# An eight-core layer stack: the scan's value rows come back from DRAM instead of from TensorE

**Profiler page.** How to read it: one execution, slowest core, us unless ns; L and a number is a source line. 1 busy time by engine, 2 the same in 40 slices (tenths; PEclk the granted TensorE clock), 3 DMA queues, 4 the chain that set the end, 5 groups by cost and what they waited for, 6 DMA issues and landing times.

```text
span 430.7 us, 6982 instructions; the slowest of 8 cores (421.1 to 430.7 us)
## 1 busy us (share of the span) xinstructions
PE 418.1 (97%) x2641; PEld 362.9 (84%) x2641; DVE 237.8 (55%) x479; ACT 209.8 (49%) x476; POOL 143.5 (33%) x124
## 2 busy tenths in 40 slices
PE   9899799999999999999999999999999999998996
PEld 4787589999898888999989889887989888784985
DVE  0131761669575774167967762758562453947342
ACT  1257313333573850433367663548653543765462
POOL 1121352748654265067755253001044211002000
PEclk9999889999999998999999999999999999999699
DMA  6999546641254762551025587434556523225671
GB/s 160 271 279 293 214 136 211 219 146 52 65 158 143 225 196 71 192 220 54 26 73 174 194 260 234 181 122 101 155 171 180 178 99 122 99 84 138 171 246 46
DMA packets 28245, 68.47 MB, mean 159 GB/s; under 512 B 3730, under 2 KB 4914, under 8 KB 25266
## 3 DMA queue, kind: packets, MB, share of 16 engines
q1 hardware_dynamic: 28212, 68.03, 50.6%
HBM read 67.77 MB, written 0.25 MB: 158 GB/s over the span
## 4 chain that ended last, share of the span: by engine, by line
PE 84%; DVE 5%; DMA 4%; SPq 4%; ACT 2%; POOL 1%; issue 1%
PE ps L968 27%; PE ps L911 21%; PE ps L948 11%; PE ps L1074 6%; PE ps L1110 5%; PE ps L1090 5%; DMA wide_raw<-weights 4%; PE ps L1096 2%; PE ps L1061 2%; PE ps L1062 2%; SPq L1603 1%; ACT pick L1136 1%; PE ps L1024 1%; SPq L1614 1%; DVE xn L1383 1%; PE ps L1011 1%
## 5 line engine op out<-in xcount | busy, mean ns | idle before, releaser
L1567 POOL TENSOR_TENSOR kv_lo<-kv_raw,kv_hi 128x512 fp32r<-128x512 f32 x64 | 83.5, 1306 | 173.7 <-ACT kv_hi L1182 173.6
L1182 ACT ACTIVATE kv_hi<-kv_raw 128x512 fp32r<-128x512 f32 x64 | 40.2, 630 | 57.7 <-PE ps L968 41.0
L1342 DVE TENSOR_TENSOR wide_lo<-wide_raw,wide_hi 128x512 fp32r<-128x512 f32 x70 | 48.4, 716 | 21.2 <-ACT wide_hi L1176 21.1
L1176 ACT ACTIVATE wide_hi<-wide_raw 128x512 fp32r<-128x512 f32 x70 | 42.7, 626 | 14.3 <-PE ps L948 8.3
L911 PEld LDWEIGHTS ps<-sx,weights 128*128 128x128 f32 x384 | 46.9, 203 | 2.4 <-DVE sx L1389 2.1
L911 PE MATMUL ps<-sx,weights 128*128 128x112 f32 x384 | 47.4, 286 | 1.3 <-DVE sx L1389 1.3
L968 PE MATMUL ps<-ctx_hi,kv_hi 128*128 128x376 f32 x128 | 46.5, 363 | 0.7 <-DVE ctx_lo L1369 0.7
L968 PE MATMUL ps<-ctx_lo,kv_hi 128*128 128x376 f32 x128 | 42.8, 334 | 0.0
L968 PE MATMUL ps<-ctx_hi,kv_lo 128*128 128x376 f32 x128 | 42.7, 334 | 0.0
L968 PE MATMUL ps<-kv_hi,ctx_hi 128*128 128x512 f32 (+1 forms) x96 | 41.4, 431 | 0.0
L968 PE MATMUL ps<-kv_hi,ctx_lo 128*128 128x512 f32 (+1 forms) x96 | 38.7, 403 | 0.0
(11 more groups left out here) (216 smaller groups left out, 825.2 us busy)
## 6 DMA issues: line engine op xcount, KB each, us to landing
weights<-weights SPq DMA_DIRECT2D x23, 1024.0 KB, 5.5
wide_raw<-weights SPq DMA_DIRECT2D x76, 256.0 KB, 4.0
kv_raw<-kv_weights SPq DMA_DIRECT2D x64, 256.0 KB, 3.2
weights<-weights SPq DMA_DIRECT2D x8, 256.0 KB, 9.3
values<-ctx_tok SPq DMA_DIRECT2D x1, 768.0 KB, 10.0
keys<-ctxT SPq DMA_DIRECT2D x4, 188.0 KB, 9.3
mix_w<-mix SPq DMA_DIRECT2D x2, 320.0 KB, 5.9
mix_a<-mix SPq DMA_DIRECT2D x2, 256.0 KB, 6.3
```

The lines of the kernel that those rows point to most:

```text
L1176: e.activation(w_hi[W_PAIR[n]][:, :], w_raw[n % NWRAW][:, :], ACT.Copy).then_inc(*W_HI.mark(n))
L1182: e.activation(kv_w_hi[n % NPAIR][:, :], kv_raw[n % NRAW][:, :], ACT.Copy).then_inc(*KV_HI.mark(n))
L1342: e.tensor_tensor(w_lo[W_PAIR[n]][:, :], w_raw[n % NWRAW][:, :], w_hi[W_PAIR[n]][:, :].bitcast(F32), ALU.subtract).then_inc(*W_LO.mark(n))
L1567: e.tensor_tensor(kv_w_lo[n % NPAIR][:, :], kv_raw[n % NRAW][:, :], hi[:, :].bitcast(F32), ALU.subtract).then_inc(*KV_LO.mark(n))
```

**Old kernel.**

| | before |
|---|---|
| median of 3 (range) | 431.98 us (430.41 to 432.84) |
| profiled execution: time, span | 432.52 us, 430.7 us |
| PE / PEld busy | 97% / 84% |
| DVE / ACT / POOL busy | 55% / 49% / 33% |
| chain that ended last | PE 84%, DVE 5%, DMA 4%, SP queue 4% |
| DMA | 68.47 MB, mean 159 GB/s |

**Computes.**

```python
# x: (8, 112, 512); r, k, v, w: (b, 112, 32, 16)
def step(s, inp):
    k_l, v_l, w_l, r_l = inp
    a = k_l[..., :, None] * v_l[..., None, :]
    out = jnp.einsum('bhs,bhst->bht', r_l, faaaa * a + s)
    s_new = a + w_l[..., None] * s
    return (s_new, out)
...
# cross-attention, twice, 16 heads of 128
qh = (q_in @ wq + bq).reshape(b, q_len, H, K)
kh = (kv_in @ wk + bk).reshape(b, t, H, K)
vh = (kv_in @ wv + bv).reshape(b, t, H, K)
...
```

**Modification.**

- The product v is copied to SBUF and written to DRAM. Rows of two value channels at a time are read back, each broadcast over the 16 partitions of its head, into one of three SBUF buffers (`v_in`: four transfers, 16 times in all). ScalarE copies a channel's row into a PSUM bank and then puts in the initial state (`start`). The 0/1 matrix, its 16 ScalarE instructions, the high and low halves of v, and the 64 spreading matmuls are gone.
- The low halves of 39 of the 64 kv weight tiles are made on VectorE instead of GpSimd.
- The first 46 kv tiles have seven raw buffers instead of three; the four new ones lie in parts of keys and values that are filled last.
- The scheduler has other nudges and slacks, so that the order of the work changes throughout.

```diff
+VJ, NVB = 2, 3
+ON_DVE = {1, 2, 3, 4, 5, 6, 8, 10, 11, 16, 18, 22, 24, 26, 28, 29, 30, 32, 34, 35, 38, 44, 45, 47, 48, 49, 50, 51, 53, 54, 55, 56, 57, 58, 59, 60, 61, 62, 63}
+MORE_RAW, MORE_UNTIL = 4, 46
+def kv_raw_ring():
+    at = [n % (NRAW + MORE_RAW) if n < MORE_UNTIL else n % NRAW for n in range(len(KV))]
+    return at, [next((m for m in reversed(range(n)) if at[m] == at[n]), None) for n in range(len(KV))]
...
-SLACK = {"PE": 1.4, "ACT": 1.8, "DVE": 0.1, "POOL": 1.0, "port": 2.5, "SP": 0.3}
+SLACK = {"PE": 0.5, "ACT": 1.1, "DVE": 0.2, "POOL": 2.0, "port": 2.6, "SP": -0.2, "fill": 5.0}
...
+        kv_raw += [keys[1][:, :, :].rearrange("p h s -> p (h s)")[:, (XH - HG) * SP + i * PART:(XH - HG) * SP + (i + 1) * PART] for i in range(2)]
+        kv_raw += [values[1][:, c, (NG - 1) * D:NG * D] for c in range(2)]
...
-            def spread(G, bank):
-                layer, j = divmod(G, HS)
-                q.wait_ge(*VLO.at(layer))
-                q.wait_ge(*PICKED.at(0))
-                claim(bank, (SCANNED, (G,)))
-                e.matmul(ps[:, bank, 0:N], pick[:, j, :], v_hi[:, :, :].rearrange("p c t -> p (c t)"), start=True, stop=False)
-                e.matmul(ps[:, bank, 0:N], pick[:, j, :], v_lo[:, :, :].rearrange("p c t -> p (c t)"), start=False,
-                         stop=True).then_inc(*SPREAD.mark(G))
+            def start(G, bank):
+                scan_bank[G] = freed[bank]
+                freed[bank] = ((SCANNED, (G,)),)
...
-            def picked():
-                q.wait_ge(*FIRST["channel"].at("channel"))
-                q.wait_ge(*FIRST["heads"].at("heads"))
-                for j in range(HS):
-                    m = e.activation(pick[:, j, :].rearrange("p (h i) -> p h i", i=HS), heads_of[:, :].unsqueeze(2).broadcast_to([P, HPT, HS]), ACT.Copy,
-                                     scale=channel[:, j:j + 1])
-                m.then_inc(*PICKED.mark(0))
...
             def start(G, bank):
-                q.wait_ge(*SPREAD.at(G))
+                for of, key in scan_bank[G]:
+                    q.wait_ge(*of.at(*key))
                 q.wait_ge(*FIRST["s0"].at("s0"))
+                q.wait_ge(*V_IN[G // VJ % NVB].at(G // VJ))
+                e.activation(four(bank)[:, :, 1:L], v_of(G), ACT.Copy)
                 e.activation(four(bank)[:, :, 0], s0_t[:, :, G % HS], ACT.Copy).then_inc(*START.mark(G))
...
+            def kv_lo_(n):
+                if n not in ON_DVE:
+                    return
+                hi = kv_w_hi[n % NPAIR]
+                q.wait_ge(*KV_HI.at(n))
+                e.tensor_tensor(kv_w_lo[n % NPAIR][:, :], kv_raw[KV_RAW_AT[n]], hi[:, :].bitcast(F32), ALU.subtract).then_inc(*KV_LO["DVE"].mark(n))
...
+            def v_out(layer):
+                q.wait_ge(*TAKEN.at(layer, "v"))
+                e.dma_start(v_rows[layer].rearrange("c p t -> p c t"), v[:, :, :]).then_inc(*V_OUT.mark(layer))
+
+            def v_in(i):
+                layer, j = divmod(VJ * i, HS)
+                q.wait_ge(*V_OUT.at(layer))
+                if i % NVB == NVB - 1:
+                    for name in MIX_ORDER:
+                        q.wait_ge(*MIXED.at(layer, name))
+                if i >= NVB:
+                    q.wait_ge(*START.at(VJ * (i - NVB + 1) - 1))
+                rows = v_rows[layer].rearrange("c (h j) t -> c h j t", j=HS)[:, :, j:j + VJ, :].rearrange("c h j t -> c h (j t)")
+                for ct in range(CT):
+                    e.dma_start(spread[i % NVB][:, ct, :], rows[ct].unsqueeze(1).broadcast_to([HPT, HS, VJ * L])).then_inc(*V_IN[i % NVB].mark(i))
```

More of the change, by code:

```diff
@@ L191 @@
 KV_STEPS = {"k": CT, "v": 3}
+ON_DVE = {1, 2, 3, 4, 5, 6, 8, 10, 11, 16, 18, 22, 24, 26, 28, 29, 30, 32, 34, 35, 38, 44, 45, 47, 48, 49, 50, 51, 53, 54, 55, 56, 57, 58, 59, 60, 61, 62, 63}
 W_PAIR, W_BEFORE = ring()
+MORE_RAW, MORE_UNTIL = 4, 46
+def kv_raw_ring():
+    at = [n % (NRAW + MORE_RAW) if n < MORE_UNTIL else n % NRAW for n in range(len(KV))]
+    return at, [next((m for m in reversed(range(n)) if at[m] == at[n]), None) for n in range(len(KV))]
+KV_RAW_AT, KV_RAW_BEFORE = kv_raw_ring()
+LAST_MORE_RAW = {i: max(n for n in range(MORE_UNTIL) if KV_RAW_AT[n] == i) for i in range(NRAW, NRAW + MORE_RAW)}
 class Work:
@@ L203, in __init__ @@
             of.readers.append(self)
-FIRST_LOADS = [("xT", 224), ("x", 224), ("vec", 149), ("ctx0", 188), ("ctx1", 188), ("ctx2", 188), ("ctx3", 188), ("ident", 64), ("tok", 768), ("rows", 32), ("channel", 8),
+FIRST_LOADS = [("xT", 224), ("x", 224), ("vec", 149), ("ctx0", 188), ("ctx1", 188), ("ctx2", 188), ("ctx3", 188), ("ident", 64), ("tok", 768), ("rows", 32),
                ("heads", 64), ("s0", 64), ("shift", 64)]
@@ L322, in keys_values @@
         att, g, name, part = KV[n]
-        kv_load.append(work("SP", moved(256), "kv_load", n, after=[*kv_load[-1:], kv_lo[n - NRAW] if n >= NRAW else None]))
+        kv_load.append(work("SP", moved(256), "kv_load", n, after=[*kv_load[-1:], kv_lo[KV_RAW_BEFORE[n]] if KV_RAW_BEFORE[n] is not None else None]))
         hi = work("ACT", act(PART), "kv_hi", n, after=[kv_load[-1], kv_last[n - NPAIR] if n >= NPAIR else None])
-        kv_lo.append(work("POOL", 1.24, "kv_lo", n, after=[hi, *kv_lo[-1:]]))
+        kv_lo.append(work("DVE", dve(PART), "kv_lo", n, after=[hi], port=True) if n in ON_DVE else work("POOL", 1.24, "kv_lo", n, after=[hi]))
         for i in range(KV_STEPS[name]):
@@ L333, in keys_values @@
             if name == "k" and i == CT - 1:
-                take = work("ACT", act(S), "kv_take", n, i, after=[w, first["vec"], *([score0, *ctx_lo] if att else [])], of=kv_heads[0])
+                last = [kv_lo[LAST_MORE_RAW[NRAW + i]] for i in range(2)] if att and g == NG - 1 else []
+                take = work("ACT", act(S), "kv_take", n, i, after=[w, first["vec"], *last, *([score0, *ctx_lo] if att else [])], of=kv_heads[0])
                 kv_tiles.setdefault((att, g, name), []).append(take)
             if name == "v" and part == PARTS - 1:
-                take = work("ACT", act(D), "kv_take", n, i, after=[w, *([weighed0] if att else [])], of=kv_heads[i])
+                last = [kv_lo[LAST_MORE_RAW[NRAW + 2 + i]]] if att and g == NG - 1 and i < 2 else []
+                take = work("ACT", act(D), "kv_take", n, i, after=[w, *last, *([weighed0] if att else [])], of=kv_heads[i])
                 kv_tiles.setdefault((att, g, name), []).append(take)
@@ L345, in works @@
     busy("first", zeroed)
-    picked = work("ACT", 3.3, "picked", after=[first["channel"], first["heads"]])
     q, done = product_by_parts(("L0", "q"), first["xT"])
@@ L369, in works @@
         x.after.append(first[t])
-    x.after.append(picked)
-    slots = work("ACT", 0.23, "bias_slots", after=[first["vec"], score0, *ctx_lo])
+    slots = [work("ACT", 0.14, "bias_slots", 0, after=[first["vec"]])]
     row = work("POOL", 0.72, "bias_rows", after=[first["rows"]])
@@ L415, in works @@
             small_used.append(mix)
+            mixes.append(mixed)
             mixx[name] = work("POOL", pool(N), "mixx", layer, name, after=[mixed])
@@ L424, in works @@
         vp = product(("R", layer, "v"), mixx["v"])
-        vh = work("ACT", act(N), "v_hi", layer, of=vp)
-        vl = work("DVE", dve(N), "v_lo", layer, after=[vh], of=vp)
-        vt = work("ACT", act(N), "take", layer, "v", after=[vl], of=vp)
+        vt = work("ACT", act(N), "take", layer, "v", of=vp)
+        v_out = work("SP", moved(224), "v_out", layer, after=[vt])
         rp = product(("R", layer, "r"), mixx["r"])
@@ L441, in works @@
             G = HS * layer + j
[L442 to L445, removed]
+            if j % VJ == 0:
+                v_in = work("SP", moved(224 * VJ) * 1.2, "v_in", G // VJ, after=[v_out, *(mixes if G // VJ % NVB == NVB - 1 else []), scanned[-VJ * (NVB - 1) - 1] if len(scanned) > VJ * (NVB - 1) else None])
+            start = work("ACT", act(N) + 0.07, "start", G, after=[v_in, scanned[-2] if len(scanned) > 1 else None], bank=True)
+            kv = work("DVE", dve(N), "kv", G, after=[start, kt], of=start)
+            scan = work("DVE", dve(2 * N), "scan", G, after=[kv, decay, gathered[-NBUF] if len(gathered) >= NBUF else None], of=start)
             scanned.append(scan)
@@ L487, in works @@
         keys_values(n)
+    slots.append(work("ACT", 0.14, "bias_slots", 1, after=[first["vec"], score0, *ctx_lo, *(kv_lo[LAST_MORE_RAW[NRAW + i]] for i in range(2))]))
     t, sc = 0, None
@@ L507, in works @@
             for i in range(HG):
-                sc = work("PE", mm(SP), "score", att, g, i, after=[q_ready[g], kv_tiles[att, g, "k"][i], slots, sc], bank=True)
+                sc = work("PE", mm(SP), "score", att, g, i, after=[q_ready[g], kv_tiles[att, g, "k"][i], slots[att], sc], bank=True)
                 scores[-1].append(sc)
@@ L547 @@
 FILL = ("kv_load", "kv_hi", "kv_lo", "kv_product", "kv_take")
[L548 to L554, removed]
@@ L555 @@
-SLACK = {"PE": 1.4, "ACT": 1.8, "DVE": 0.1, "POOL": 1.0, "port": 2.5, "SP": 0.3}
```

(75 more changed lines are left out.)

47 lines of the change are left out of this document (17 added, 30 removed).

**Predicted.** The prediction took TensorE to bound the kernel where the change acts. From 432 us it took 14.1 us for spreading matmuls and 1 us for the opening, and added 3 us for gaps: about 420 us, range 413 to 428 us.

**After the run.** Slower: a run takes 0.64% more time than it did.

The changed kernel takes 433.61 us (median of 17 runs) against 431.6 us before (17 runs): a ratio of 1.0064, with a 95% interval of 1.0041 to 1.0086. It is slower, by a little. Times here are medians of all runs, while a ratio compares the kernels run side by side and leaves out the runs in which one die's cores show a lower granted clock, so a quotient of two times can differ a little from the ratio. The forecast was 420 us, with 413 to 428 us as the range; both the time and the direction are wrong.

What follows compares the result with a forecast made beforehand.

Steps and rivals of the forecast that it cites:

- TensorE bounds the kernel: In both scan stretches TensorE is busy throughout, 31.0 of 31.0 and 28.0 of 28.0 us, at full granted clock.
- its freed time gets filled: In the scans, context projections move up into freed TensorE time, if extra raw buffers and split low halves keep them ready.
- taking the 64 spreading matmuls off TensorE is worth 14.1 us: On the chain that ended last, a pair of spreading matmuls takes 0.44 us; removing 32 pairs saves 14.1 us.
- leaving out the 0/1 matrix gives 1 us in the opening: ScalarE's 4.64 us building the matrix leaves the opening's chain; other work waits right behind, so 1 us is counted.
- gaps at the two scan starts and later cost 3 us: At scan starts, and later where fewer projections are left to cover the softmax chains, gaps take 3 us off the gain.
- the sum: For the whole kernel: 432 - 14.1 - 1 + 3, about 420 us.
- the additions lie on engines with room: In the scans, added work lies mostly on engines with room: ScalarE gains 32 PSUM copies, busy 12.1 of 31 us.
- The other side: Late broadcast reads and a busy VectorE grow each scan stretch some 8 us, ending about 434 us; chance of slower 0.06.

**Why the prediction was wrong.**

The main cause of the outcome: the scan's rows of v come back from DRAM too late, so TensorE stands at the sums over the heads and then runs at a lower clock. In the changed kernel's own order, with the write and the reads left out and all else kept, the time was 419.21 us, a ratio of 0.969 to the kernel before; with them it is 433.61 us, a ratio of 1.0064. The changed kernel has a gain of the size that was forecast, and the path through DRAM takes it all and 2 us more: the larger part by the wait for the rows, the rest by its traffic.

**That TensorE bounds the kernel, and that its freed time gets filled: right.** The projections of the context did move up: 111 of their matmuls instead of 195 are left for the cross-attentions and the MLP, which take 163.2 us instead of 180.3.

**That taking the 64 spreading matmuls off TensorE is worth 14.1 us: right in size, as far as the runs can tell.** With the DMA left out TensorE was busy for 404.8 us instead of 418.1, and the kernel ran at 0.969 of the time before (0.9624 to 0.9756); of 431.6 us that is 13.4 us less, with 10.5 to 16.2 us as the interval. That kernel also has the extra raw buffers, VectorE's low halves and the new order, so the gain is that of all of them together. No run tells them apart.

**That leaving out the 0/1 matrix gives 1 us in the opening: wrong, but small.** The first layer norm begins at 46.12 us instead of 45.95. Other work waited right behind, as the prediction had said. The traces resolve it no better, for the same opening took 48.0 us, at a mean clock of 0.93, in one of the other kernels with this order.

**That gaps at the two scan starts and later cost 3 us: this is the step that failed.** The path from the copy of v to the first multiplication by k was not priced at all. In layer 0 it took 14.5 us, from 68.2 to 82.7 us: 0.55 us for the copy, 7.5 us for the write to land, 2.0 us until the last of the first four reads was issued, 3.7 us until that one landed, and ScalarE's copy. Not all of it is a loss: with the DMA left out, in the same order, 9.0 us passed between the two, and 8.5 instead of 15.5 us in layer 1. So the two scans started 5.5 and 7.0 us late. Later reads were late again, with 7.9 us of the chain in the middle of the first scan. TensorE's order is fixed, so it stood at the head sums, although the context matmuls behind the first of these, at 87.2 us, had their weights: no engine made a high or low half between 77 and 86.7 us, so theirs had been made before. The term measured about 16 us in the two recurrent attention stretches (each from a recurrent layer's first layer norm to its second), 184.3 us with the DMA and 168.5 without: 7.9 us of standing and 8.0 us of the same 1138 matmuls taking longer.

**The clock was missing from the sum.** Half of that loss isn't idle time. TensorE stood 2.53 us ahead of a head sum and the granted clock of that window was 0.70; after other stands, of 1.15 and 4.25 us, it was 0.50, the lower level of 1.2 GHz, through 4 us of full work. The Trainium skill, on the page "TensorE: Matmul & The Clock Gate" in "The HAM clock gate", says that the gate lowers the clock when the engine has been idle and that activity releases it. By that rule matmuls behind a gap run slower for a while, and the trace agrees: the clock fell at the stands and was back at 1.00 in the window from 124 us, with TensorE at work without a gap from 116 us on. Here a gap cost about twice, once as it passed (7.9 us) and once after it (8.0 us).

**That the additions lie on engines with room: right about busy time, wrong as an argument.** ScalarE's 32 copies and VectorE's low halves were harmless; they are in the kernel that ran at 419.21 us. The prediction set 27.2 us of VectorE's work against stretches of 31 and 28 us, but these leave out the first steps of each scan: from the first multiplication to the last the scans took 33.1 and 31.7 us. DMA had room too, being busy 0.30 and 0.22 of those stretches before. But the scan needs the rows at a certain time, and a busy share says nothing of how long one of them takes. With every transfer made and only the wait for the rows' data dropped, the time was 423.63 us (ratio 0.9832): lateness is the larger part, the traffic and the queue it holds are the smaller. Their part shows in the first recurrent layer, where two loads of context weights took 12.0 and 8.5 us to land amid the reads, and 3.0 and 2.6 us with the DMA left out.

**The other side was described well and held too unlikely.** The prediction's one sentence on it had each scan stretch grow by some 8 us from late broadcast reads, ending at about 434 us. Against the same order without the DMA the stretches grew by 8.5 and 7.4 us, and the time is 433.61 us. That the low halves on VectorE had a part in it isn't shown; they cost nothing where the DMA was left out. Slower got a chance of 0.06, although what speaks for it (a 256 KB load took 4.0 us to land, and a write has to come first) was on the page of the kernel before.

**How the loss is shared.** With the reads taken from an array that was ready, so that nothing waited for the write, the time was 422.66 us (ratio 0.9752); that is most of the way to 0.969. So the wait for the written v is the main piece. What was left then stood in the first recurrent attention stretch, 4.7 us more than without the DMA; with nobody waiting for the rows it was 4.5 us. So the traffic alone can account for the rest, and a cost of late reads beside it isn't shown. Moving the write to ScalarE's queue didn't shorten it: the two writes took 6.2 and 7.6 us instead of 7.5 and 6.9, and the kernel 434.42 us. The Trainium skill, on the page "DMA: Bandwidth & Descriptors" in "Issuing engines are not separate DMA queues", says that transfers begun by different engines run on the same DMA engines and interleave; by that rule another queue shouldn't help, and the run agrees. Why the write takes 7 us where a store of the same 224 KB at the end takes 2.3 to 2.4 us, the runs don't settle.

**What to carry to other kernels.**

When a value is moved off the bounding engine onto a path through DRAM, price the path in time to landing, write and read and issue, under the load of that moment, and ask what the bounding engine has to do meanwhile in the order it was given; a low busy share of DMA is no answer. Keep the order and drop only the wait or the data to see what it costs, for in a kernel whose order comes from a tuned scheduler a part taken alone measures a new order: with the spread put back on TensorE and everything ordered anew, the kernel took 448.02 us, slower than both kernels compared here. And add to a gap on TensorE what the matmuls behind it lose at a lower clock; here that was as much again.

**What was not expected of the hardware.**

- A write of 224 KB to DRAM took 5.5 to 7.6 us to land in the middle of the kernel, over all kernels that made it and from either of two queues, and a store of the same size took 2.3 to 2.4 us at its end.
- Two loads of context weights, 256 KB each, took 3.0 and 2.6 us to land with the write and the reads left out, and 11.3 and 6.8 us in the changed kernel.
- One broadcast read of 112 KB holds SyncE's queue for 0.57 us at least and 2.36 us at most. With four for two scan steps that is a good part of the 3.4 us in which VectorE does these steps (2 x (616 + 1087) ns).

The line of the reads in the changed kernel (ns min/median/max), and its write:

```profile
L1691 SPq DMA_DIRECT2D v_spread<-v_rows x64: 567/572/2362, 76.2 to 223.6; - x64
L1679 SPq DMA_DIRECT2D v_rows<-v x2: 377/380/382, 68.7 to 184.0; - x2
```

- The Trainium skill, on the page "DMA: Bandwidth & Descriptors" in "Rules for kernel authors", says that an outermost dimension smaller than 16 confines a transfer to at most as many DMA engines. The broadcast reads have 8 heads outermost; no run here shows on how many engines they ran.
